# A residual input load moved ahead of the stack loads in a batch loop

### Which function is being tuned?

```python
# layer 0
x = x + _L0_conv_ref(_gn(x), qkv_w, qkv_b, proj_w, proj_b, alpha)   # 8 heads, softmax(q k^T / sqrt(32)) v, diffusion, proj
# layer 1
t = _to_tokens(x)
t = t + _L1_attn_ref(_ln_t(t), Wq, bq, Wk, bk, Wv, bv)              # window of +-3 tokens
t = t + _L1_ffn_ref(_ln_t(t), Wr, br, W1, ..., Wo, bo)              # 8 experts
x = _from_tokens(t, x)
```

### What does the change do?

The load of `x2` moves from the end of SyncE's turn into its loop over pairs, at pair 3, behind `shift_out(b + 1, 0)`. There it first waits until both banks of the second mean have been read (units 56 and 57) and until the store of `x2` is done. `shift_out(b + 1, 1)`, which in most turns stood behind the store of `xw`, moves with it to the place behind the load, ahead of the last two stacks' loads. The store of `xw` stays last. No other engine's program changes.

```diff
                     elif ahead:
                         shift_out(b + 1, 0)
-                        if not post:
+                    if pair == 3:
+                        if post:
+                            for half in range(2):
+                                Q[half].wait_drained(sp, b - 1, ("mean", 1))
+                            sp.wait_ge(t_stored, FREE_DMA + b * 16)
+                        sp.dma_start(x2[:, :, :], x_v[b]).then_inc(x_again, 16)
+                        if ahead:
                             shift_out(b + 1, 1)
                     if ahead:
                         T[1].wait_drained(sp, b, ("score", pair, UNITS - 1))
 ...
                 if post:
                     Q[1].wait_drained(sp, b - 1, ("spread", 1))
                     sp.dma_start(n_d[b - 1], xw[:, :, 4:4 + N]).then_inc(n_stored, 16)
-                    if ahead:
-                        shift_out(b + 1, 1)
-                    sp.wait_ge(t_stored, FREE_DMA + b * 16)
-                sp.dma_start(x2[:, :, :], x_v[b]).then_inc(x_again, 16)
```

### What did one profiled run look like?

How to read it: one execution, slowest core, us unless ns; L and a number is a source line. 1 busy time by engine, 2 the same in 40 slices (tenths; PEclk the granted TensorE clock), 3 DMA queues, 4 the chain that set the end, 5 groups by cost and what they waited for, 6 DMA issues and landing times. The chain is left out here.

```text
span 3198.3 us, 43249 instructions
## 1 busy us (share of the span) xinstructions
PE 2952.4 (92%) x15220; PEld 1958.3 (61%) x15220; DVE 1837.3 (57%) x3276; ACT 1582.9 (49%) x2876; POOL 476.5 (15%) x334
## 2 busy tenths in 40 slices
PE   4889998998998998998998997789999999999998
PEld 3435455555555555554554553558888888888887
DVE  4555565555565565565565463236666666666665
ACT  1444554554554554554554454425555555555554
POOL 3121222222221221221221201310000000000000
PEclk9999999999999999999999998869999999999999
DMA  3112112113113113113113113110100010000000
GB/s 102 34 27 60 21 41 87 21 37 91 21 23 105 21 21 107 21 21 107 21 21 93 21 21 92 66 41 18 36 7 33 7 39 33 7 33 13 33 20 13
DMA packets 40202, 130.63 MB, mean 41 GB/s; under 512 B 6728, under 2 KB 16080, under 8 KB 34768
## 3 DMA queue, kind: packets, MB, share of 16 engines
q1 hardware_dynamic: 35808, 112.59, 12.9%
q0 software_dynamic: 4208, 15.73, 1.9%
HBM read 43.89 MB, written 33.55 MB: 24 GB/s over the span
## 5 line engine op out<-in xcount | busy, mean ns | idle before, releaser
L1309 DVE TENSOR_REDUCE row_max<-bank 128x1 f32<-128x512 f32 x1024 | 657.5, 684 | 488.0 <-PE bank L835 486.7
L1128 ACT ACTIVATE prob<-bank 128x512 f32<-128x512 f32 x1024 | 557.3, 597 | 431.4 <-PE bank L886 428.5
L865 PE MATMUL bank<-prob,v 128*32 128x512 f32 x2048 | 508.5, 618 | 0.0
L865 PE MATMUL bank<-prob,ones 128*32 128x512 f32 x2048 | 507.8, 618 | 0.0
L835 PE MATMUL bank<-stack 96*128 96x512 f32 x1024 | 416.6, 460 | 74.7 <-DVE row_max L1309 30.9
L886 PE MATMUL bank<-stack 98*128 98x512 f32 x1024 | 398.6, 459 | 16.4 <-ACT prob L1128 11.3
L835 PEld LDWEIGHTS bank<-stack 96*128 96x128 f32 x1024 | 176.0, 190 | 351.7 <-DVE row_max L1309 166.1
L1768 ACT ACTIVATE z<-z,norm_shift,norm_scale 128x512 f32<-128x512 f32 x256 | 199.5, 779 | 259.1 <-DVE h_lo L1812 259.1
L1757 ACT ACTIVATE z<-z,norm_shift,norm_scale 128x512 f32<-128x512 f32 x256 | 199.0, 777 | 224.0 <-DVE h_lo L1799 166.6
L1799 DVE TENSOR_TENSOR h_lo<-z,h_hi 128x512 fp32r<-128x512 f32 x256 | 176.6, 690 | 225.5 <-ACT h_hi L1759 225.5
L886 PEld LDWEIGHTS bank<-stack 98*128 98x128 f32 x1024 | 186.0, 192 | 115.5 <-ACT prob L1128 54.7
(11 more groups left out here) (198 smaller groups left out, 4898.7 us busy)
## 6 DMA issues: line engine op xcount, KB each, us to landing
stack<-qk_parts SPq DMA_DIRECT2D x192, 256.0 KB, 4.9
xin<-x SPq DMA_DIRECT2D x8, 1024.0 KB, 7.2
x<-x SPq DMA_DIRECT2D x8, 1024.0 KB, 7.5
tokens_after_attention<-x SPq DMA_DIRECT2D x8, 1024.0 KB, 3.9
tokens_normed<-xn_padded SPq DMA_DIRECT2D x8, 1024.0 KB, 8.6
x_normed<-tokens_normed SPq DMA_DIRECT2D x8, 1024.0 KB, 4.8
tokens<-tokens_after_attention SPq DMA_DIRECT2D x8, 1024.0 KB, 4.8
out<-tokens POOLq DMA_DIRECT2D x16, 512.0 KB, 3.2
```

The source lines that it names most:

```text
L865: last = pe.matmul(O[half][col:col + HD, :], ones[:, 0:HD] if i else v[:, t, h * HD:(h + 1) * HD], prob[:, u % 4, ab, :], start=t == 0, st ...
L1128: act.activation(prob[:, u % 4, ab, :], T[ab].tile[:, :], ACT.Exp, scale=HEAD_SCALE)\
L1309: dve.tensor_reduce(mx[:, h % 2, t, half:half + 1], M[half].tile[:, :], AXX, ALU.max)\
```

### What were the times without the change?

| | before |
|---|---|
| median of 3 runs | 3203.77 us (3200.26 to 3204.18) |
| profiled execution, its own time | 3199.89 us |
| span of the profile | 3198.3 us |
| TensorE matmul busy | 2952.4 us (92%) |
| TensorE weight load busy | 1958.3 us (61%) |
| VectorE busy | 1837.3 us (57%) |
| ScalarE busy | 1582.9 us (49%) |
| GpSimd busy | 476.5 us (15%) |
| mean granted clock of TensorE | 0.962 |
| load of `x2`, issue to landing, median of 8 | 7.5 us |

### What did the forecast say?

The prediction took TensorE, stalled at the head of six turns, as the bound: 33.0 us of gaps plus 10.8 us of low clock, less some 4 us, gives about 40 us gained, so 3164 us, range 3154 to 3181 us.

### Faster or slower?

The edit saved 1.1% of the run time.

The changed kernel took 3162.44 us, the median of 6 runs, against 3199.64 us for the kernel before in 6 runs that include those beside it. The ratio is 0.9891 with a 95% interval of 0.9866 to 0.9916: faster by 1.1%, about 35 us (0.0109 x 3199.64), between 27 and 43 us. The ratio is not the quotient of the two medians, which lie 37.2 us apart.

The account below looks back on a forecast made before the run.

Parts of the forecast that it names:

- TensorE is what the turn waits for, and its 33.0 us of gaps go.: Head of six turns: TensorE waits for VectorE to empty a bank before the projection's second half; removing this saves 33.0 us.
- the sum: Gain over six turns: 33.0 us of gaps plus 10.8 us at the low clock, 43.8 us at most.
- Each gap costs 1.8 us more by the low clock, 10.8 us in all.: Behind each of six gaps: 3.6 us at half clock, about half of it lost, 10.8 us together.
- The load, asked for some 28 us sooner, is in long before it is wanted.: Load of x2 in SyncE's queue: asked for soon after the first shift, in by about 758 us, wanted near 779 us.
- It also leaves the crowded stretch.: Load of x2: its new place lies outside the stretch with DMA engines 96% busy; no separate gain given.
- Moving the second shift ahead of the stack loads doesn't show.: End of SyncE's turn: stack loads may start a microsecond or so later, but are used only near 797 us.
- The rival: Shift issues (3.60 us) delay stack loads in six turns: 22 us added, about 3225 us; slower by over 0.2% had chance 0.02.
- Some 4 us taken off for a later wait.: Deduction from the 43.8 us: a later wait takes part of the gain back, leaving about 40 us.

### Why was the prediction right?

The forecast was 3164 us, in a range of 3154 to 3181, and a gain of about 40 us: 33.0 us of gaps, 10.8 us of low clock behind them, less 4 us for a later wait. Measured were 3162.44 us and 35 us (27 to 43). The main cause of the gain: the residual's input, asked for behind 2.5 MB of SyncE's other transfers, landed about 6 us after VectorE wanted it in six of the eight turns, and TensorE stood still behind VectorE. Asked for as soon as its buffer is free (at unit 57 of the turn's 64), it is there some 25 us before it is wanted, and with the load alone moved the kernel took 3160.34 us, 0.9881 of the kernel before.

That the forecast came within 2 us of the median is in part luck. It was reckoned from a median of three runs, 3203.77 us; six runs of the same kernel gave 3199.64 us. The gain was put some 5 us too high (3 us by the medians) and the start 4 us too high, and the two nearly cancel.

- **TensorE is what the turn waits for, and its 33.0 us of gaps go.** Right. The waits of VectorE for the load (36.3 us) and of TensorE for VectorE (33.0 us) are absent from the trace after the change. One turn of the loop takes 235.9 us in place of 243.4 us, 7.5 us less where the sum has 7.3 (43.8 / 6), so the time was not given back elsewhere within the turn.
- **Each gap costs 1.8 us more by the low clock, 10.8 us in all.** Right, and shown by itself: with 20 useless matmuls in each gap and the load still late, the 12 matmuls behind it took 2.9 us in place of 4.75, and the kernel was faster by 0.38% (interval 0.19 to 0.57%), 12 us; by the medians it was 6.8 us. The reading under this step, nine matmuls where eighteen could have run, is too generous: at one in 0.23 us, as they run at the full clock, 3.6 us hold 15 or 16. The Trainium skill, "TensorE: Matmul & The Clock Gate", section Terms, prices the time under the low clock at that time multiplied by one minus the granted ratio, which is half of it here. Applied to the 3.6 us in which TensorE worked, the rule gives 1.8 us, and the trace agrees within 0.1 us (1.85). The low clock within the gap cost nothing of its own: there the mean granted clock of 0.75 over 5.4 us means some 2.7 us at the low level, but no matmul ran in them.
- **The load, asked for some 28 us sooner, is in long before it is wanted.** Right: counted from the first stack load of the turn, it went out 15.5 us ahead in place of 13.8 us behind (means of six turns), so 29 us sooner. It took 4.9 us as the median, in an empty stretch, where it had taken 7.5 us in the full one.
- **It also leaves the crowded stretch.** True, but the gain doesn't rest on it: the DMA engines are full during the projection after the change too (share 0.97), and TensorE runs through it.
- **Moving the second shift ahead of the stack loads doesn't show.** Right: moved alone it gave a ratio of 1.0013 (0.9991 to 1.0035), and put back alone it took nothing of the gain. The stack loads did start later, by 0.6 us where "a microsecond or so" was allowed. The rival, in which the stack loads become the next wait, fails: TensorE's waits on stack loads stayed near 10 us in all (9.8 us before, 10.2 us after).
- **Some 4 us taken off for a later wait.** No such wait was found, and no row stood behind the 4 us. In the stretch of the profiled executions that holds all six gaps the change is worth 42.5 us, and with the load alone moved 39.2 us, near the undiminished sum of 43.8 us. The runs as a whole show less, 35 us by the ratio and 37.2 us by the medians, and the sum lies just above the interval (27 to 43). So the 4 us brought the forecast nearer by chance. The few us between were not traced to a cause. Single runs of either kernel spread over 19 to 32 us, and this spread goes with the granted clock.

### What carries over to other kernels?

A transfer that the next stage needs should be asked for when its buffer comes free, not where the code happens to end: here the buffer stood free for some 30 us while 2.5 MB of less urgent transfers went ahead of it. Where the DMA engines were full, what counted was the number of bytes asked for ahead of the transfer, not when the instruction that asks for it ran: 2.3 us sooner, past a few KB, gained nothing; 5.6 us sooner, past 1 MB, gained 2.3 us. And an idle gap of TensorE is to be priced with the slow stretch behind it, here 1.8 us on top of 5.5.

### What did the runs show of the hardware?

- The issue of a transfer took longer when the DMA engines were full. The load of `x2` took SyncE 0.39 us to issue in the empty stretch and 0.60 to 1.25 us in its old place; two shift issues took 1.34 us ahead of the stack loads and 3.60 us behind them. To save this time of SyncE's gained nothing: with the second shift alone moved, the load was asked for sooner but landed 9.1 us after its issue as the median, in place of 7.5. The Trainium skill, "DMA: Bandwidth & Descriptors", section "Issuing engines are not separate DMA queues", says that transfers started by any engine run on the same 16 DMA engines and interleave, and that issue time is usually small beside the transfer. The traces agree on the first: with the load asked for ahead of the 1 MB store, both slowed, the load from 7.5 to 10.1 us and the store from 8.6 to 10.6 us to land, as medians. On the second they agree for the load in its old place, 1.12 us of issue at the median against 7.5 us to land.
- Additional work saved time here. 120 matmuls that nobody reads made the kernel faster by 0.38% (12 us; 6.8 us by the medians), and the granted clock stayed at 1.00 behind the gap in place of 0.50.
- Runs of one kernel differ with the mean granted clock. The kernel before had a run of 3185.27 us at 0.968 and one of 3211.2 us at 0.959; the changed kernel 3146.03 us at 0.971 and 3177.63 us at 0.961. In both, 0.01 of clock goes with some 30 us, nearly as much as the change itself brings. The traces show where a part of it lies. If the granted clock is read in stretches of 1 us over the five turns, TensorE was at the low level for 61 us before the change, of which 34 us (6.8 us a turn) lay at the gaps; the other 27 us lay elsewhere in the turns. After the change it was 31 us, all of it elsewhere, and with the load alone moved 44 us. So the change takes away the low clock at the gaps and not the rest, and the rest differs from turn to turn (3 to 14 us) in kernels that do the same work. What brings it is not shown.
